# Post-norm transformer layer on one core: later norm step and store, earlier split of the first heads' outputs, another order of the first three projection units

### Which function is being tuned?

```python
x = hidden                                   # (2, 512, 512)
q = rms_norm(x @ Wq + bq, gq)                # (2, 512, 4096), normed over 4096
k = rms_norm(x @ Wk + bk, gk)
v = x @ Wv + bv
attn = softmax(einsum("bhqd,bhkd->bhqk", q, k) / sqrt(128))
x = layernorm(x + einsum("bhqk,bhkd->bhqd", attn, v).reshape(2, 512, 4096) @ Wo + bo)
gate, up = (x @ w.T + (x @ a.T) @ b.T for w, a, b in (gate_lora, up_lora))
hidden = silu(gate) * up
x = layernorm(x + hidden @ down_w.T + (hidden @ down_a.T) @ down_b.T)
```

### Which lines change?

- First units: ScalarE evicts unit 1's products before it finishes unit 0, VectorE adds unit 1's outputs ahead of `combine` and of the squares, TensorE runs product 2 of unit 2 ahead of product 7, and its wait for the last split of x moves from the end of unit 1 to the start of unit 2 (the same place in its order). Unit 3 is taken out of the loops, and on VectorE it begins with the squares that were left over.
- First heads of sequence 0: the last unit's addition, square and weight split come after the first two score tiles on VectorE; the last two squares go to the buffer `xst` and are added at the end of the heads. The second Wv slab is loaded two loads sooner.
- Start of sequence 1: the four `invert` are called ahead of the first head; `apply` is put two by two inside heads 1 and 3, and SyncE issues the K, Q and Wv loads of two more pairs of heads before it waits for the norm and stores its rows.
- First four heads' outputs: their split goes to buffers of its own, in heads 28 and 29, and its low half is done by VectorE alone (before: one by VectorE, three by GpSimd, in the last two heads).
- Wo's third group is loaded before the low-rank and gate/up weights.

```diff
@@ SyncE
-                load_w(0, use0(b, "attend") + 1, wv_v[:, :, W2:2 * W2])
-                if b:
-                    for c in range(TC):
-                        sp.wait_ge(ln_done, c + 1)
-                        sp.dma_start(x1_dram[c * P:(c + 1) * P, :], res_a[:, c, :]).then_inc(x1_out[0], 16)
-                with sp.Fori(0, PAIRS - 2) as p:
+                    if e == 0:
+                        load_w(0, use0(b, "attend") + 1, wv_v[:, :, W2:2 * W2])
+
+                def pair_loads(p):
                     sp.wait_ge(k_ready, h0 + 2 * p + 3)
                     load_k(b, 2 * p + 4, 0)
...
+                if b:
+                    for p in range(2):
+                        pair_loads(p)
+                    for c in range(TC):
+                        sp.wait_ge(ln_done, c + 1)
+                        sp.dma_start(x1_dram[c * P:(c + 1) * P, :], res_a[:, c, :]).then_inc(x1_out[0], 16)
+                with sp.Fori(2 * b, PAIRS - 2) as p:
+                    pair_loads(p)
...
                 if b == 0:
+                    sp.wait_ge(added[JC12], SETS)
                     load_xT(1)
...
+                load_wo(b, 2)
                 if b == NB - 1:
...
-                load_wo(b, 2)
@@ GpSimd
+                    k_low(1, 1)
                     pool.wait_ge(rms_step, 3)
                     for c in range(TC):
                         neg_maxima(0, 0, c)
-                    k_low(1, 1)
-                    add_square(JC22, SETS - 1, 1)
-                    add_square(JC12, SETS - 1, 1)
...
-                oT_low(1)
...
-                oT_low(2)
-                oT_low(3)
+                if b == 0:
+                    for j in (JC22, JC12):
+                        add_square(j, SETS - 1, 1)
@@ ScalarE
             evict(JC12, PLAIN_BANK[0], 0, 0, 0, 0, p5_done, c12_ready, 1)
+            p1_evict(1, 0, 1, 0, 1)
             t_high(2)
+            high_a(2, 1, 0)
+            p7_evict(1, 0, 1, 0, 1)
             t_high(0)
-            high_a(2, 1, 0)
+            u2_evict(1, 0, 1, 0, 1)
             evict(JC22, PLAIN_BANK[1], 0, 0, 0, 0, p3_done, c22_ready, 1)
             square_first(JC22)
+            high_s23(2, 0)
+            high_a22(2, 0)
+            high_s14(0)
             square(JC12, 0, 0)
+            square(JC11, 1, 1)
             half = PAIRS // 2
-            p1_evict(1, 0, 1, 0, 1)
-            p7_evict(1, 0, 1, 0, 1)
-            high_s23(2, 0)
-            u2_evict(1, 0, 1, 0, 1)
-            square(JC11, 1, 1)
-            high_s14(0)
-            high_a22(2, 0)
...
-                head_step(HEADS - 4 + e, e, False, PAIRS * (b + 1) - 2, e == 0)
+                head_step(HEADS - 4 + e, e, False, PAIRS * (b + 1) - 2, e == 0, early=2 * e)
@@ VectorE
             xb_low(8, traw[:, 0, :, :], xc_lo[:, 8:10, :], xc_hi[:, 8:10, :], 9)
+            c11_add(1, 1)
             combine(2, 1, 0)
+            c21_add(1, 1)
+            low_s23(2, 0)
+            c22_add(1, 1)
+            low_a22(2, 0)
+            low_s14(2, 0)
             dve.wait_ge(acc_zero, 1)
             add_square(JC21, 0, 0)
-            c11_add(1, 1)
-            low_s23(2, 0)
             add_square(JC12, 0, 0)
+            add_square(JC11, 1, 0)
+            combine(3, 1, 1)
+            low_a(3, 1)
+            c11_add(2, 0)
+            low_s23(3, 1)
+            add_square(JC21, 1, 0)
+            add_square(JC22, 1, 0)
+            add_square(JC12, 1, 0)
             nc.vector.tensor_tensor(gqk[:, :], gqk[:, :], gk_c[:, :], ALU.mult).then_inc(bias_ready, 1)
             half = PAIRS // 2
-            with dve.Fori(1, half) as i:
+            period(0, 3, 1, 0, (2, 0))
+            with dve.Fori(2, half) as i:
...
-            c22_add(SETS - 1, 1)
-            add_square(JC21, SETS - 1, 1)
-            first_wv()
...
                     scale_scores(h0, 0, 1, FIRST_S[b])
+                    c22_add(SETS - 1, 1)
+                    add_square(JC21, SETS - 1, 1)
+                    first_wv()
...
                     for c in range(TC):
                         stats(c)
+                    for c in range(TC):
+                        invert(c)
...
                 if b:
-                    head_step(h0, 0, 0, False, use0(b, "attend") + 1, PAIRS * b)
-                    for c in range(TC):
-                        invert(c)
-                    for c in range(2):
-                        apply(c)
-                    head_step(h0 + 1, 1, 1, False, next_pair=PAIRS * b + 1)
-                    for c in range(2, TC):
-                        apply(c)
...
+                    pair_steps(0, odd=(lambda: apply(0), lambda: apply(1)))
+                    pair_steps(1, odd=(lambda: apply(2), lambda: apply(3)))
+                with dve.Fori(2 * b, PAIRS - 2) as p:
+                    pair_steps(p)
...
+                pair_steps(PAIRS - 2, (nothing, nothing, lambda: oT_low(0)),
+                           (lambda: oT_low(1), lambda: oT_low(2), lambda: oT_low(3)))
@@ TensorE
-            with pe.Fori(1, PAIRS // 2) as i:
+            pe.wait_ge(xb_ready[8], 1)
+            period(2, 0, True, late=True)
+            period(3, 1, True)
+            with pe.Fori(2, PAIRS // 2) as i:
...
                 merge_four(1)
+                merge_four(2)
                 if b == 0:
                     pe.wait_ge(pT_ready, TC * HEADS + 2)
                     sum_q(1)
-                merge_four(2)
```

More of the change, by code:

```diff
@@ L137, in layer_kernel @@
         res = (res_a, slots)
+        with ExitStack() as region:
+            region.enter_context(nc.sbuf_tensor("below_early", [P, 14, S], F32))
+            early_hi = region.enter_context(nc.sbuf_tensor("early_hi", [P, 4, S], F32R))
+            early_lo = region.enter_context(nc.sbuf_tensor("early_lo", [P, 4, S], F32R))
         v_hi, v_lo = w_hi[1], w_lo[1]
@@ L142, in oT_buffers @@
             if early:
-                return xT_hi[:, m, :], xT_lo[:, m, :]
+                return early_hi[:, m, :], early_lo[:, m, :]
             if m < 2:
@@ L245, in layer_kernel @@
         oT_hi_ready = sem("oT_hi_ready")
-        oT_first = sem("oT_first")
         oT_early = sem("oT_early")
@@ L558, in add_square @@
                 total = acc[:, 2 * kind + j // 2, :]
-                nc.gpsimd.tensor_tensor(total, total, slots[:, 4 + j, :], ALU.add).then_inc(added[j], 1)
+                nc.gpsimd.tensor_tensor(total, total, xst[:, j, :], ALU.add).then_inc(added[j], 1)
             def store_x1(b):
@@ L608, in _ @@
                                 wv_low(use0(b, "attend") + p + 1, c)
[L611 to L614, removed]
                 for c in range(TC):
@@ L728, in c12_evict, with square @@
                 evict(JC12, A_BANK[r], i, r, kind, p, p3_done, c12_ready, n + 1)
-            def square(j, n, r):
+            def square(j, n, r, to=None):
                 act.wait_ge((c11_ready, c21_ready, c12_ready, c22_ready)[j], n + 1)
@@ L733, in square @@
                     act.wait_ge(added[j], n)
-                nc.scalar.activation(slots[:, 4 + j, :], c_out[r][:, j, :], ACT.Square).then_inc(squared[j], 1)
+                dst = slots[:, 4 + j, :] if to is None else to[:, j, :]
+                nc.scalar.activation(dst, c_out[r][:, j, :], ACT.Square).then_inc(squared[j], 1)
             def qk_high(hh, e, i, pair):
@@ L882, in _ @@
                         exps(0, 0, c)
-                    square(JC22, SETS - 1, 1)
-                    square(JC12, SETS - 1, 1)
+                    square(JC22, SETS - 1, 1, xst)
+                    square(JC12, SETS - 1, 1, xst)
                 else:
@@ L895, in oT_high, with head_step @@
                     nc.scalar.activation(oT_buffers(m, early)[0], os[:, hh, :], ACT.Copy).then_inc(oT_hi_ready, 1)
-                def head_step(hh, e, last, pair, next_k=True, reload=False):
+                def head_step(hh, e, last, pair, next_k=True, reload=False, early=None):
                     h = h0 + hh
@@ L906, in head_step @@
                         exp_table()
[L907 to L911, removed]
                     if more:
@@ L914, in head_step @@
                     pT_high(h, 2)
+                    if early is not None:
+                        oT_high(early, early, True)
                     if more:
@@ L917, in head_step @@
                     pT_high(h, 3)
+                    if early is not None:
+                        oT_high(early + 1, early + 1, True)
                     if e and not last:
@@ L929, in head_step @@
                         qk_high(hh + 3, 1 - e, 0, pair + 1 + e)
-                    if last and not e:
-                        oT_high(2, 2, True)
-                        oT_high(3, 3, True)
                 if b:
@@ L1388, in _, with oT_low, head_step @@
                         stats(c)
+                    for c in range(TC):
+                        invert(c)
                     v_low(PAIRS * b, 0)
-                def head_step(h, hh, e, last, use=None, pair=None, next_pair=None):
+                def oT_low(m):
```

(49 more changed lines are left out.)

### What did one profiled run look like?

One profiled execution on the slowest core, in us unless ns is written; L12 is line 12 of the kernel. 1 busy time (PEld: TensorE's weight loads), 2 busy tenths in 40 slices (PEclk: granted clock), 3 DMA queues, 4 the chain that ended last, 5 costly groups with the idle time before them and its releaser, 6 DMA issues.

```text
span 1362.0 us, 24599 instructions
## 1 busy us (share of the span) xinstructions
PE 1341.8 (99%) x7153; PEld 1144.2 (84%) x7153; DVE 1026.1 (75%) x2421; ACT 872.6 (64%) x1668; POOL 292.0 (21%) x449
## 2 busy tenths in 40 slices
PE   8999999999999999999999899999999999999998
PEld 7888888888888888888888688888888778888786
DVE  7888878888888888888657788888888766554324
ACT  6676767767777777777454677777777645333222
POOL 0000000003233233233301323323323310122212
PEclk9999999999999999999999899999999999999999
DMA  5445554444232232231522222223222353321002
GB/s 170 164 163 173 174 171 154 169 155 153 78 90 64 77 92 63 76 92 41 191 93 87 91 77 84 70 77 86 68 77 85 85 169 109 122 68 35 12 1 92
DMA packets 95299, 139.58 MB, mean 102 GB/s; under 512 B 8640, under 2 KB 47248, under 8 KB 95264
## 3 DMA queue, kind: packets, MB, share of 16 engines
q1 hardware_dynamic: 94656, 137.58, 32.2%
q0 software_dynamic: 320, 1.05, 0.2%
q10 hardware_dynamic: 288, 0.52, 0.1%
HBM read 101.37 MB, written 37.75 MB: 102 GB/s over the span
## 4 chain that ended last, share of the span: by engine, by line
PE 90%; DVE 3%; issue 2%; DMA 2%; POOL 1%; ACT 1%; SPq 0%; POOLq 0%; DVEq 0%; ACTq 0%
PE bank L1563 16%; PE bank L1565 16%; PE bank L1564 16%; PE bank L1750 8%; PE bank L1620 7%; PE bank L1622 7%; PE bank L1621 7%; PE bank L1730 4%; PE bank L1726 4%; PE bank L1725 4%; DMA w_stage<-wo 1%; DMA xraw<-xT 1%; DVE pT_lo L1360 1%; PE bank L1585 0%; DMA w_stage<-wv 0%
## 5 line engine op out<-in xcount | busy, mean ns | idle before, releaser
L854 ACT ACTIVATE slots<-slots,neg_max,rq 128x512 f32<-128x512 f32 x256 | 208.6, 815 | 103.3 <-POOL neg_max L581 101.1
L1360 DVE TENSOR_TENSOR pT_lo<-bank,pT_hi 128x512 fp32r<-128x512 f32 x256 | 176.1, 688 | 91.6 <-ACT pT_hi L860 91.6
L569 POOL TENSOR_TENSOR qk_lo<-kbuf,qk_hi 128x512 fp32r<-128x512 f32 x64 | 82.9, 1296 | 538.5 <-ACT qk_hi L743 538.5
L860 ACT ACTIVATE pT_hi<-bank 128x512 fp32r<-128x512 f32 x256 | 145.1, 592 | 49.1 <-PE bank L1750 48.0
L1342 DVE CUSTOM_DVE_ANT_0 slots<-bank,rk_rows 128x512 f32<-128x512 f32 x256 | 175.2, 685 | 0.0
L1750 PE MATMUL bank<-ident,slots 128*128 128x128 f32 x1024 | 143.6, 273 | 1.0 <-DVE slots L1355 1.0
L1750 PEld LDWEIGHTS bank<-ident,slots 128*128 128x128 f32 x1024 | 121.7, 141 | 18.5 <-DVE slots L1355 1.2
L1726 PE MATMUL bank<-w_hi,xT_lo 128*128 128x256 f32 x512 | 127.4, 282 | 0.0
L1725 PE MATMUL bank<-w_hi,xT_hi 128*128 128x256 f32 x512 | 127.1, 281 | 0.0
L1620 PE MATMUL bank<-xc_hi,ws_hi 128*128 128x512 f32 x310 | 122.2, 394 | 3.6 <-ACT c_out L716 3.6
L1621 PE MATMUL bank<-xc_lo,ws_hi 128*128 128x512 f32 x310 | 121.2, 391 | 0.0
(11 more groups left out here) (207 smaller groups left out, 3285.2 us busy)
## 6 DMA issues: line engine op xcount, KB each, us to landing
kq_scratch<-c_out SPq DMA_DIRECT2D x128, 256.0 KB, 2.0
w_stage<-wv SPq DMA_DIRECT2D x32, 512.0 KB, 3.8
kbuf<-kq_scratch SPq DMA_DIRECT2D x64, 256.0 KB, 2.8
qbuf<-kq_scratch SPq DMA_DIRECT2D x64, 256.0 KB, 2.7
w_stage<-wo SPq DMA_DIRECT2D x32, 512.0 KB, 3.5
ws_stage<-wq SPq DMA_DIRECT2D x16, 512.0 KB, 3.9
ws_stage<-wk SPq DMA_DIRECT2D x15, 512.0 KB, 3.9
gu_stage<-gate_w SPq DMA_DIRECT2D x5, 512.0 KB, 4.1
```

The costliest lines, as they stand in the source:

```text
L854: nc.scalar.activation(slots[:, s, :], slots[:, s, :], ACT.Exp, bias=neg_max[:, s:s + 1], scale=rq[:, TC * of + c:TC * of + c + 1], accum_ ...
L1360: nc.vector.tensor_tensor(pT_lo[:, j % 2, :], bank[2 + j % 2][:, :], f(pT_hi[:, j % 2, :]), ALU.subtract).then_inc(pT_ready, 1)
```

### What were the times without the change?

| | before |
|---|---|
| time, median of 3 runs | 1363.77 us (1362.41 to 1363.80) |
| profiled execution: its own time, span of its trace | 1364.73 us, 1362.0 us |
| TensorE busy | 1341.8 us (99%) |
| VectorE busy | 1026.1 us (75%) |
| ScalarE busy | 872.6 us (64%) |
| GpSimd busy | 292.0 us (21%) |
| mean granted TensorE clock | 0.995 |

### What happened to the run time?

New time over old: 0.9888, so faster.

The changed kernel takes 1348.38 us (median of 4 runs, 1348.21 to 1348.52) against 1363.78 us (4 runs, 1362.41 to 1364.36): a ratio of 0.9888, with a 95% interval of 0.9871 to 0.9906.

The account below looks back on a forecast made before the run. TensorE, busy 1341.8 of 1362.0 us, sets the end; only idle time and low-clock cost can be won back. 3.8 + 6.4 + 3.2 - 1.5 = 11.9 us, rounded down to 11: 1352.8 us, between 1349.3 and 1357.5.

Parts of the forecast that it names:

- what it took off for VectorE: Heads 28 and 29, heads 1 and 3: 1.5 us deducted for three more splits, 1.2 us for norm steps.
- the early split: First four heads' outputs, split in heads 28 and 29: saves two waits of 1.0 us in all, against 1.5 us for VectorE.
- Unit 1 waits for an eviction: Product 6 in unit 1: 3.6 us wait and 1.7 us low clock won back, less 1.5 us, net about 3.8 us.
- The wait behind the queue: Sequence 1: 4.4 us wait, 2.6 us low clock and most of 0.8 us between heads go; about 6.4 us after deduction.
- The deduction: Heads 1 and 3: norm steps of 1.8 us each against about 1.6 us spare on VectorE; 1.2 us taken off.
- Wo's third group loaded sooner: Third Wo group, loaded ahead of the gate weights: saves the 1.2 us wait.
- The start of sequence 0: First heads of sequence 0: gains about 1 us of the remaining L1360 waits.
- the two deductions of 1.2 and 1.5 us: VectorE: 1.2 us for norm steps inside heads 1 and 3, 1.5 us for three more splits in heads 28 and 29.
- The strongest way to the other side: VectorE falls behind in units 2, 3 and heads 1, 3, 28, 29; waits of 3 us or more; 1368 us; slower 0.03.

### Why the forecast had the cause right and the size too small

The main cause, stated outright: in the kernel before, SyncE's in-order queue held the K loads of sequence 1 behind four stores that waited for the layer norm. TensorE stood idle for 4.4 us and then ran at 0.76 of its clock over 11 us. With the loads put ahead of the stores and nothing else changed, the kernel took 1357.93 us against 1364.69 us, and the head concerned 10.93 us against 17.02 us: 6.1 us of the 15.6 us by which the whole change shortened the span. The forecast had this cause and its size right.

The step of the forecast that failed is what it took off for VectorE: 1.5 us for more splits in heads 28 and 29 and 1.2 us for the norm's steps inside heads 1 and 3. Neither cost TensorE anything that the traces show. The first did most harm, together with the waits beside it, which cost more than their rows: the early split stood in the sum at -0.5 us and measured 2.8 us.

Point by point, each with the forecast's step first:

- Unit 1 waits for an eviction; with the low clock behind it 5.3 us, less 1.5 us for new waits, net 3.8 us. This was right: the start of the heads came 3.4 us sooner (331.36 to 327.98 us), 3.5 us with the units' order alone, and the new waits in unit 2 were 0.5 us for VectorE and 1.1 us for ScalarE. But about 1.6 us of the gain are the low clock behind the wait, and that did not come in every trace of a kernel with the old order (last section).
- The wait behind the queue, the low clock and most of a pause between heads, up to 7.8 us, less 1.2 us, about 6.4 us. The first part was right: the two stretches concerned lost 6.8 + 1.1 = 7.9 us, 6.1 us by the queue's order, and 1.9 us came back when the norm's steps alone were put back between the heads. The deduction failed. It took 1.8 us for each pair of norm steps, from the row of the first pair, against 1.6 us of spare VectorE time in a head. But that row holds a slow step. The four steps before and after (duration in ns, shortest/median/longest):

```profile
L1138 DVE TENSOR_SCALAR res_a<-res_a,ln_mv,ln_rstd x4: 535/540/1406, 760.1 to 771.3; 128x512 f32<-128x512 f32 x4
```

```profile
L1138 DVE TENSOR_SCALAR res_a<-res_a,ln_mv,ln_rstd x4: 543/544/545, 756.8 to 779.0; 128x512 f32<-128x512 f32 x4
```

  The step of 1406 ns ran while GpSimd was busy with a K split. In the new place a pair takes 1.1 us, not 1.8 us, which fits into 1.6 us. VectorE was busy 9.3 and 9.2 us of 10.2 us in those heads, and TensorE waited for nothing.
- The early split saves two waits of 1.0 us, less 1.5 us for VectorE's splits in heads 28 and 29. Here the sum was wrong by most. The split alone shortened head 30 to 31 by 1.4 us in each sequence, 2.7 us in all (2.8 us with the whole change), and cost nothing. The head with three more splits, sequence 1's head 29, before and after (us from:to and length, then busy us of TensorE, its weight loads, VectorE, ScalarE, GpSimd, and the granted clock):

```profile
1051.89:1062.04 10.15, 10.15 (x66) 9.01 (x65) 8.24 (x25) 7.51 (x16) 2.06 (x5) 1.00 0.04 17
```

```profile
1037.80:1047.96 10.16, 10.16 (x67) 9.02 (x65) 9.81 (x28) 8.33 (x18) 3.28 (x5) 1.00 0.04 17
```

  VectorE was busy 9.81 in place of 8.24 us, its own waits for ScalarE shrank from 1.9 to 0.3 us, and the head is as long as before. The waits on the other side were worth more than the forecast gave them. In each sequence the stretch from head 30 to 31 lost one wait of 0.5 us on GpSimd and one of 0.3 us on VectorE's split of the transposed probabilities, and it became 1.4 us shorter; the first pair of norm steps, too, shows as a wait of 0.8 us and cost 1.1 us. A row counts from the modelled end of the last matmul. In the streams here a 512-column matmul is shown 0.39 us long while the next starts 0.23 us after it, so that 0.16 us of every wait lies under the matmul ahead of it, and the first start after a wait is followed by the second 0.31 to 0.35 us later.
- Wo's third group loaded sooner saves 1.2 us. This was wrong: the stretch concerned became 0.1 us shorter, since a new wait of 1.1 us came in the merge, and with that load alone put late again the changed kernel took 1348.19 us, the same within the measurement, and waited for neither.
- The start of sequence 0 gains about 1 us of the remaining waits for the split of the transposed probabilities. The size was near, 1.5 us from head 0 to head 1 and 0.1 us after it, but by luck: of those waits only 0.2 us lie there. What went was another, which the forecast did not name, 1.0 us for VectorE's scaling of the probabilities. TensorE's waits there in the kernel before:

```profile
PE bank L1750 <- DVE slots L1355: 1.0, 1, 1.0
PE bank L1563 <- DVE pT_lo L1360: 0.2, 1, 0.2
```

  Which of the moves (the second Wv slab two loads sooner, or VectorE's order) did it was not tried alone.

With the terms as measured, 3.4 + 7.9 + 2.8 + 0.1 + 1.6 = 15.8 us; the forecast had 11.9 us, rounded down to 11. Without the two deductions of 1.2 and 1.5 us its own terms would have come to 14.6 us, 1349.2 us. The strongest way to the other side, VectorE falling behind and new waits of 3 us or more lowering the clock again, did not happen: the longest new wait is 1.1 us and the clock stayed full.

What stays open: the traces put the wait of 1.1 us that the kernel after shows in the merge down to GpSimd's additions running beside VectorE's splits: with the additions held back the splits took 0.7 us again in place of 1.7 us, and the wait was gone. But that is one trace of each kernel, and in how many executions the wait comes is not known: it is absent, too, in another trace with the same code in the merge.

### What carries over to other kernels?

Where a queue runs in order, ask of each entry that waits for late work what stands behind it: four stores that nobody needed soon cost 6.1 us, because loads that were needed at once came after them. When TensorE streams without gaps, a wait costs more than its row (here some 0.3 us more for each, and the low clock after a long one), while work put on an engine that is 80 to 90% busy may cost nothing as long as its own waits can shrink (VectorE went from 81% to 97% of a head here); deduct for it only what the trace of that engine shows to be late. Take an operation's length from its undisturbed rows, and look at what ran beside the slow ones. Look up, too, at which place a wait's row lies before a change there is credited with it.

### What did the runs show of the hardware?

The low clock after a wait came in some executions only. Unit 1's wait was 3.6, 3.2 and 3.6 us in the traces of the kernel before, with the queue's order alone and with the split alone, and the same stretch behind it ran at 0.75 in the first two and at full clock in the third:

```profile
26.50:33.30 6.80, 6.06 (x20) 4.85 (x21) 6.01 (x13) 5.00 (x10) 0.00 (x0) 0.75 0.54 176
```

```profile
26.50:33.30 6.80, 6.61 (x22) 5.35 (x23) 6.01 (x15) 4.86 (x10) 0.00 (x0) 0.75 0.49 165
```

```profile
26.50:33.30 6.80, 6.52 (x29) 5.42 (x30) 6.73 (x17) 5.11 (x10) 0.00 (x0) 1.00 0.56 193
```

From the end of the wait to head 0 it took 304.12 us in the first two and 302.52 us in the third, so that the low clock there cost 1.6 us where it came. The scatter of the times points the same way: 16 runs of the kernel before on one chip lay between 1361.76 and 1368.77 us, and three variants of the changed kernel there, which all hold both the new units' order and the new queue's order, 4 runs each, within 1.1 us each. But the clock at these two waits is not shown to be all of it: 8 runs with the queue's order alone, which keeps unit 1's wait, lay 5.9 us apart, far more than 1.6 us, and 7 runs with the split alone, which keeps both waits, only 2.1 us.

VectorE and GpSimd slow each other in some operations and not in others. Beside GpSimd's additions, VectorE's subtractions with both inputs in SBUF took 1.7 to 1.8 us in place of 0.68 us, and a norm step (one tensor, scaled by two scalars) 1.4 us in place of 0.54 us beside a K split. VectorE's subtraction of a row in SBUF from a PSUM bank kept its 0.69 us throughout the heads, in each of which GpSimd splits a K. The Trainium skill (GPSIMD Engine Reference, Key points) says that GpSimd shares its SBUF interfaces with VectorE and contends with instructions that have two SBUF inputs or run in a mode with two ports; the rows agree for the two inputs, and that the norm step runs in such a mode no run here shows.
